# Last stage of a two-layer graph kernel: GpSimd makes the low part of every fourth block of weights

## What was changed

On blocks with `t % 4 == 3` (12 of 49) `weights_low` moves from VectorE to GpSimd, with a semaphore of its own, `d_split_by_gpsimd`. TensorE, and VectorE before it overwrites a slot, wait on the semaphore of the engine that has the block. GpSimd's powers are put between its subtractions, at the places where VectorE asks for them.

```diff
+        def by_pool(t):
+            return t % 4 == 3
+
+        def wait_split(eng, J, t):
+            if by_pool(t):
+                eng.wait_ge(pool_split, J * POOL_TILES + len([u for u in range(t + 1) if by_pool(u)]))
+            else:
+                eng.wait_ge(split, J * (TILES - POOL_TILES) + len([u for u in range(t + 1) if not by_pool(u)]))
+
+        def free_weights(eng, J, t):
+            before_t = [u for u in range(t) if slot(u) == slot(t)]
+            if before_t:
+                wait_split(eng, J, before_t[-1])
+            elif not isinstance(J, int) or J >= 1:
+                wait_split(eng, J - 1, max(u for u in range(TILES) if slot(u) == slot(t)))
...
                 def weigh(J, t):
...
-                    free_block(dve, split, J, t)
+                    free_weights(dve, J, t)
...
-                        if t >= (1 if finish else 2):
+                        if t >= (1 if finish else 2) and not by_pool(t - 1):
                             weights_low(J, t - 1)
...
             with pool.If(flag == 0):
-                rstds()
+                def weights_low(J, t):
+                    pool.wait_ge(rounded, J * TILES + t + 1)
+
+                    free_block(pool, used, J, t)
+                    nc.gpsimd.tensor_tensor(wl[:, slot(t), :], wgt[:, slot(t), :], wh[:, slot(t), :],
+                                            ALU.subtract).then_inc(pool_split, 1)
+
+                def body(J, finish):
+                    for t in range(TILES):
+                        if by_pool(t):
+                            weights_low(J, t)
+                        r, late = divmod(t - FINISH - 2, APART)
+                        if finish and late == 0 and 0 <= r < GROUP:
+                            rstd(J - 1, r)
+
+                groups(pool, body)
+                for r in range(GROUP):
+                    rstd(GROUPS - 1, r)
...
-                        pe.wait_ge(split, J * TILES + t + 1)
+                        wait_split(pe, J, t)
```

More of the change, by code:

```diff
@@ L1612, in weigh_and_sum @@
         weighted, rounded, split, used = kit.sem("d_weighted"), kit.sem("d_rounded"), kit.sem("d_split"), kit.sem("d_used")
+        pool_split = kit.sem("d_split_by_gpsimd")
         done = kit.sem("d_done")
@@ L1653, in slot @@
             return t % 4 if t < THREES else (t - THREES) % 3 if t < THREES + 9 else (t - THREES - 9) % 4
+        def by_pool(t):
+            return t % 4 == 3
+        POOL_TILES = len([t for t in range(TILES) if by_pool(t)])
+        def wait_split(eng, J, t):
[9 more added lines that the diff above has]
+                wait_split(eng, J - 1, max(u for u in range(TILES) if slot(u) == slot(t)))
         def late_spread(t):
@@ L1825, in body @@
                             normalise(J - 1, r)
-                    weights_low(J, TILES - 1)
+                    if not by_pool(TILES - 1):
+                        weights_low(J, TILES - 1)
                 groups(dve, body)
@@ L1911, in gpsimd, with rstd @@
             flag = pool.value_load(c["flag"][0:1, 0:1], min_val=0, max_val=1)
+            def rstd(J, r):
+                pool.wait_ge(var_ready, LAST_NORMS + J * GROUP + r + 1)
+                nc.gpsimd.tensor_tensor(rs[:, r:r + 1], ve[:, r:r + 1], c["half"][:], ALU.pow).then_inc(rstd_ready, 1)
             def rstds():
@@ L1915, in rstds @@
                     for r in range(GROUP):
-                        pool.wait_ge(var_ready, LAST_NORMS + J * GROUP + r + 1)
-                        nc.gpsimd.tensor_tensor(rs[:, r:r + 1], ve[:, r:r + 1], c["half"][:], ALU.pow).then_inc(rstd_ready, 1)
+                        rstd(J, r)
             with pool.If(flag == 0):
-                rstds()
+                def weights_low(J, t):
[13 more added lines that the diff above has]
+                    rstd(GROUPS - 1, r)
             with pool.Else():
@@ L1961, in body @@
                     pe.wait_ge(low_ready, TILES)
-                    pe.wait_ge(split, J * TILES + TILES)
+                    for t in range(together, TILES):
+                        wait_split(pe, J, t)
                     for r in range(GROUP):
```

## The program it belongs to

```python
h = x @ W
s, t = h @ a[:256], h @ a[256:]
e = jnp.exp(-leaky_relu(s[src] + t[dst], 0.2))
rowsum = segment_sum(e, src, num_segments=n)
h_prime = segment_sum(e[:, None] * h[dst], src, num_segments=n) / rowsum[:, None]
x = _layernorm(x + relu(h_prime))
```

## The kernel as it stood

| | |
|---|---|
| time, median of 3 runs | 2437.64 us |
| profiled execution | span 2433.8 us, beside timed runs of 2433.0, 2441.94 and 2437.64 us |
| TensorE busy | 2369.9 us (97%) |
| VectorE busy | 1927.3 us (79%) |
| ScalarE busy | 1286.1 us (53%) |
| GpSimd busy | 584.7 us (24%) |

### Profiler output for the unedited kernel

The page is one execution under the profiler, slowest core; times in us unless marked ns, Lnnn a source line. Parts: engine busy times, 40 slices in busy tenths (PEclk is TensorE's granted clock), DMA queues, the critical chain, the costliest instruction groups (busy, mean ns, idle before and its releaser), DMA issues.

```text
span 2433.8 us, 47315 instructions
## 1 busy us (share of the span) xinstructions
PE 2369.9 (97%) x16121; PEld 1981.3 (81%) x16121; DVE 1927.3 (79%) x3252; ACT 1286.1 (53%) x2174; POOL 584.7 (24%) x679
## 2 busy tenths in 40 slices
PE   7999889999999999989999999899999999999997
PEld 5777667877777777766666666799999999999997
DVE  8999966666666666567776775799989898989897
ACT  2333378888888888724444444554343334343433
POOL 5999910000000001044343442000101010101010
PEclk9999989999999999999999999999999999999999
DMA  2111133333333333341242201455464646464643
GB/s 80 48 47 46 34 120 123 123 126 139 132 123 123 124 124 138 131 152 33 75 118 77 76 31 42 119 130 107 93 124 93 123 88 126 92 123 92 126 92 84
DMA packets 416749, 243.11 MB, mean 100 GB/s; under 512 B 333872, under 2 KB 408368, under 8 KB 410320
## 3 DMA queue, kind: packets, MB, share of 16 engines
q1 hardware_dynamic: 408336, 231.40, 34.6%
q10 hardware_dynamic: 7056, 6.43, 0.8%
q0 software_dynamic: 1200, 3.28, 0.5%
HBM read 48.25 MB, written 112.48 MB: 66 GB/s over the span
## 4 chain that ended last, share of the span: by engine, by line
PE 49%; issue 34%; POOL 2%; DMA 1%; SPq 0%; ACT 0%; DVE 0%; POOLq 0%; ACTq 0%
PE b_pagg L1533 24%; PE u_hf L664 10%; PE u_mo L648 7%; PE b_pcounts L1544 6%; POOL d_rstd L1917 2%; PE u_tp L637 2%; PE u_tp L708 0%; DMA u_agg<-agg 0%; DMA e_pair<-in_pairs,e_idx_now 0%; SPq L596 0%; ACT b_counts L1572 0%; ACT b_counts L1573 0%; SPq L169 0%; SPq L173 0%; DMA agg<-b_sums 0%
## 5 line engine op out<-in xcount | busy, mean ns | idle before, releaser
L1943 PE MATMUL d_acc<-d_rows_high,d_weights_high 128*128 128x258 f32 x2401 | 678.7, 283 | 7.4 <-DVE d_weights_low L1799 5.3
L1944 PE MATMUL d_acc<-d_rows_low,d_weights_high 128*128 128x258 f32 x2401 | 677.5, 282 | 0.0
L1945 PE MATMUL d_acc<-d_rows_high,d_weights_low 128*128 128x258 f32 x2401 | 677.0, 282 | 0.0
L1533 PE MATMUL b_pagg<-x_parts,b_counts 128*128 128x512 f32 x2401 | 608.9, 403 | 0.0
L1888 ACT CAST d_weights_high<-d_weights 128x896 fp32r<-128x896 f32 x343 | 323.6, 945 | 480.6 <-PE d_acc L1945 257.2
L1533 PEld LDWEIGHTS b_pagg<-x_parts,b_counts 128*128 128x128 f32 x2401 | 437.9, 189 | 92.4
L1943 PEld LDWEIGHTS d_acc<-d_rows_high,d_weights_high 128*128 128x128 f32 x2401 | 454.1, 189 | 7.9 <-issue 7.9
L1944 PEld LDWEIGHTS d_acc<-d_rows_low,d_weights_high 128*128 128x128 f32 x2401 | 454.1, 189 | 0.0
L1945 PEld LDWEIGHTS d_acc<-d_rows_high,d_weights_low 128*128 128x128 f32 x2401 | 454.0, 189 | 0.0
L1799 DVE TENSOR_TENSOR d_weights_low<-d_weights,d_weights_high 128x896 fp32r<-128x896 f32 x343 | 372.5, 1086 | 46.4 <-ACT d_weights_high L1888 44.9
L1791 DVE SCALAR_TENSOR_TENSOR d_weights<-d_s_exp,d_t_cap,d_counts 128x896 f32<-128x896 f16 (+1 forms) x343 | 392.5, 1145 | 7.6 <-issue 6.2
(11 more groups left out here) (171 smaller groups left out, 2772.3 us busy)
## 6 DMA issues: line engine op xcount, KB each, us to landing
edge_counts<-b_counts SPq DMA_DIRECT2D x49, 1568.0 KB, 5.2
node_table<-u_table SPq DMA_DIRECT2D x7, 903.0 KB, 4.9
qx<-in_x SPq DMA_DIRECT2D x49, 128.0 KB, 2.0
x_table<-x_tile ACTq DMA_DIRECT2D x49, 128.0 KB, 1.7
agg<-b_sums SPq DMA_DIRECT2D x49, 128.0 KB, 4.2
u_x<-x_table SPq DMA_DIRECT2D x7, 896.0 KB, 5.3
u_agg<-agg SPq DMA_DIRECT2D x7, 896.0 KB, 7.4
u_nodes<-in_x SPq DMA_DIRECT2D x7, 896.0 KB, 5.1
```

The lines of the kernel that those rows point to most:

```text
L1533: last = nc.tensor.matmul(pagg[:, o, :], ca[:, o, hi, :], x1_parts[:, hi].rearrange("p m d -> p (m d)"), start=(hi == 0), stop=(hi == TILE ...
L1943: nc.tensor.matmul(acc[:, r, 0:HT], a, high[:, t, :], start=(t == 0), stop=False)
L1944: nc.tensor.matmul(acc[:, r, 0:HT], a, low[:, t, :], start=False, stop=False)
L1945: return nc.tensor.matmul(acc[:, r, 0:HT], b, high[:, t, :], start=False, stop=(t == TILES - 1))
```

## Forecast, written ahead of the run

TensorE bounds the last stage before the change; after it VectorE would, at 10.3 us for four blocks against 10.0. Losses of 22 us (later groups) and 11 us (first), less vanishing waits, about 30 us: 2467 us, range 2433 to 2495.

## Measured

Change in run time: +0.98%.

The kernel after takes 2461.84 us (median of 4 runs, 2458.55 to 2464.5) against 2437.07 us of the kernel before: a ratio of 1.0098, with a 95% interval of 1.0079 to 1.0116, so 24.8 us slower. The profiled executions have spans of 2462.8 and 2433.8 us, 29.0 us apart: that of after was its longest run (2464.5 us), that of before its shortest (2433.0 us).

The account below looks back on a forecast made before the run.

Parts of the forecast that it names:

- TensorE sets the pace and the change can't give much back: Last stage: TensorE busy 626.0 of 628 us, 10.0 us for four blocks; at most 5.3 us of waits to regain.
- GpSimd's subtraction takes about 2.1 us: Every fourth block's low part: about 2.1 us for 896 columns, from 1.27 us for 512 and 0.78 for 256.
- The power of a single column, 0.62 us in one stage and 1.31 in this one, shows an exclusion that also works the other way.: Last stage: GpSimd is held until VectorE's operation ends; conversely VectorE stands for the 2.1 us of GpSimd's subtraction.
- Four blocks cost VectorE 10.3 us throughout the later groups, 22 us in all.: 9.2 - 1.1 + 2.1 plus handing over, against TensorE's 10.0: 0.3 us over some 73 fours in six groups.
- The first group loses 11 us.: First group: VectorE's four blocks already take 9.9 us; 1.0 more is 0.9 too much, twelve times.
- The other way it could have ended, VectorE running on beside GpSimd at 2433 us,: Last stage: TensorE stays the bound and 5.3 us of waits go; chances given: faster 0.12, within 0.3% 0.25.

## Review

### Why the prediction was right, and which terms were off

The main cause: while GpSimd's subtraction runs, VectorE stands. The subtraction works for about 2.07 us, a VectorE operation that meets it is stretched by 1.8 to 1.9 us (normalise 0.41 to 2.21 us, `weigh` 1.14 to 3.0 us), and VectorE was relieved of only 1.0 us. VectorE had next to no slack in more than half of the blocks, so its work there no longer fitted into TensorE's pace, and TensorE, which had set the pace, waited for it. What shows it: with all subtractions left on VectorE and the same GpSimd subtraction added for nobody, the kernel took 2526.1 us, 89 us more than before; with GpSimd writing zeros in place of reading and subtracting, as late as in the change (3.2 us after ScalarE's rounding, for 3.1) and clear of VectorE's normalise, it took 2444.0 us; and with normalise moved likewise but the subtraction kept, 2464.1 us, as slow as the change itself.

The prediction was 2467 us, 2433 to 2495, slower; the measured time is 2461.8. Point by point:

- **TensorE sets the pace and the change can't give much back.** Right, and no run fell below the kernel before. But the 5.3 us in which TensorE waited for the low part, which the forecast took off, did not vanish: in the kernel after its matmuls waited 10.4 us for VectorE's low part and 7.2 us for GpSimd's. The forecast's terms, 22 and 11 less 5.3, make 27.7 us, and not the 30 that it used.
- **GpSimd's subtraction takes about 2.1 us**, from the slope of its 256 and 512 column operations. That slope gives 2.0 us, not 2.1; the shortest took 2.11 us. The mean of 2.82 us includes its own standing until VectorE's running operation ends, 0.85 us in the place shown. What it adds to the VectorE operation that it meets is a little less than the forecast's 2.1: 1.80 us on a normalise, 1.93 on a `weights_low`.
- **The power of a single column, 0.62 us in one stage and 1.31 in this one, shows an exclusion that also works the other way.** This was the step that carried the forecast, drawn from one pair of rows, and the runs bear it out. In the kernel with 56 fills two such powers show GpSimd's side of it: one that began 0.06 us before a `weigh` took 0.55 us, one that began 0.14 us into a `weigh` took 1.42. The Trainium skill, "SBUF — State Buffer", section "Who interferes with whom", says that a VectorE instruction with two SBUF inputs contends with a GpSimd instruction that reads SBUF, not with one that only writes it. The traces agree: `weigh` had 3.0 us beside the subtraction and a mean of 1.144 us beside fills.
- **Four blocks cost VectorE 10.3 us throughout the later groups, 22 us in all.** The sum held (17.0 us in five groups, 5.4 us in the last with the end), but not the picture behind it, and that it held is in part luck. Over the later groups VectorE was busy 9.9 us for four blocks after the change, still below TensorE's 10.06: by that mean nothing would have been lost. The 9.2 us of the forecast were such a mean. In the 28 blocks of a group in which VectorE also adds and normalises it needed 9.94 us before and 10.76 after; in the rest it needs 9.12 us after. Seven fours at 0.7 us too much are 4.9 us a group, of which 3.4 came through. That the ring, by which VectorE runs ahead in the light blocks, took the other 1.5 us is worked out, not tried.
- **The first group loses 11 us.** This was the most mis-sized term: it lost 4.4 us. VectorE's full 20 us were read as if they stood for the group, and over the whole of it VectorE was busy 121.3 of 128.7 us. After, it is busy 128.8 of 133.1, so its idle time fell from 7.4 to 4.3 us: part of the holds fell into waits that it had anyway.
- **The other way it could have ended, VectorE running on beside GpSimd at 2433 us,** did not occur.

A wrong turn on the way is worth as much. With 56 short fills in place of the subtraction I expected 2441 us, and it took 2494.5: the average slack had misled me again, and normalise, which has one tensor input, was held through all the fills. TensorE's waits pointed at GpSimd's late output; moving one VectorE instruction by a block, with the output still 3.2 us behind the rounding (3.75 before that move), took 50 us off. The engine named in a wait was only the last link of a chain in which VectorE was the full one.

Not settled: some 4 to 7 us by which the kernels with fills and the one with every eighth block stay above before. Part of it is seen. `normalise` still meets some fills, and with 56 fills the clamp ahead of the division (128x7, once a group) is held too, 2.76 us for 0.16. A group takes 0.6 to 1.0 us more than before, and the stage began 2 to 3 us later in these profiles. Why it began later wasn't tried; the profile of before was of its shortest run.

### What to carry to other kernels

Before work is moved from VectorE to GpSimd, look for a GpSimd instruction that is longer beside VectorE's two-input operations than elsewhere. If they exclude each other and VectorE is nearly full, the move can be expected to pay only if GpSimd's time for the piece is below VectorE's; here it was 2.07 us for 1.0, and no run tried a piece that GpSimd makes faster. Weigh the new load against the slack of the tightest stretch, not of the stage; and move an instruction out of an overlap, or run the suspected work with nobody waiting for it, before you believe the name in a wait.

### What was not expected of the hardware

Fills by GpSimd, which read nothing, leave VectorE's operations with two SBUF tensor inputs alone (1.144 us with 1.145 before) but hold the normalise, one 128x256 float32 tensor input from SBUF with two scalars for each partition: 0.41 us alone, 1.29 us where it met seven fills and 2.88 us with 56 of them. The Trainium skill, "SBUF — State Buffer", section "Who interferes with whom", counts `tensor_scalar` among the operations that, when their operands allow it, can enter a mode in which VectorE takes the pair of ports that it shares with GpSimd; the hold beside pure writes agrees with that, and no row here shows the mode itself. The same section says that whoever issues first has the pair for the whole instruction. Here VectorE got no turn between 56 instructions of GpSimd, 2.67 us together: it came on only after the last. In the profile each of them lasts 0.11 us and they start 0.048 us apart, so that they overlap and leave no moment free.

In a row, GpSimd's fills took about 0.15 us each for 128 columns (1.08 us for seven) and 0.048 us each for 16 (2.67 us for 56).
